# Two of eight ring units made by ScalarE from two loaded ones in a CIN-and-tower kernel

**Profile.** How to read it: one execution, slowest core, us unless ns; L and a number is a source line. 1 busy time by engine, 2 the same in 40 slices (tenths; PEclk the granted TensorE clock), 3 DMA queues, 4 the chain that set the end, 5 groups by cost and what they waited for, 6 DMA issues and landing times.

```text
span 396.3 us, 4405 instructions
## 1 busy us (share of the span) xinstructions
PE 334.4 (84%) x1722; PEld 138.2 (35%) x1722; DVE 310.7 (78%) x160; ACT 100.1 (25%) x188; POOL 289.4 (73%) x159
## 2 busy tenths in 40 slices
PE   4858076949995378999989995999999999998997
PEld 4757011313221022344324231353342335332435
DVE  6951148859994899997997999569989998995900
ACT  0001004050504132036203800163038006505102
POOL 5777787649797985888797979067728992499840
PEclk9897666987999579999999998999999999999999
DMA  6895999999999989999999799949999999800000
GB/s 148 208 263 154 240 250 250 234 225 263 280 243 242 246 208 254 261 256 281 252 252 244 194 254 253 262 117 246 239 239 243 244 246 251 201 0 1 2 0 0
DMA packets 43016, 81.69 MB, mean 206 GB/s; under 512 B 16339, under 2 KB 24800, under 8 KB 42930
## 3 DMA queue, kind: packets, MB, share of 16 engines
q1 hardware_dynamic: 24970, 75.11, 76.7%
q10 hardware_dynamic: 14346, 5.36, 5.6%
q0 software_dynamic: 3680, 0.95, 2.2%
HBM read 79.23 MB, written 5.35 MB: 213 GB/s over the span
## 4 chain that ended last, share of the span: by engine, by line
PE 46%; POOL 18%; DMA 13%; issue 9%; DVE 8%; SPq 4%; ACT 2%; ACTq 0%; DVEq 0%; POOLq 0%
PE y_ps L594 38%; DMA ring<-x_dram 11%; POOL pz L373 9%; POOL emb L353 9%; DVE z L408 4%; SPq L288 4%; DVE z L393 3%; PE m_ps L655 3%; PE m_ps L664 2%; PE m_ps L656 1%; DMA emb<-in_tbl,idx 1%; ACT x_ps L481 1%; DMA x_dram<-x0t 1%; PE m_ps L639 1%; DVE zin L422 1%
## 5 line engine op out<-in xcount | busy, mean ns | idle before, releaser
L408 DVE TENSOR_TENSOR z<-x_ps,ring 128x2048 f32<-128x2048 f32 x92 | 204.5, 2280 | 27.7 <-ACT x_ps L481 18.9
L373 POOL TENSOR_TENSOR pz<-xdup,ring 128x2048 f32<-128x2048 f32 x36 | 163.1, 4556 | 55.3 <-ACT xdup L481 41.4
L594 PE MATMUL y_ps<-z,wl 128*64 128x512 f32 x736 | 173.7, 612 | 14.0 <-DVE z L408 14.0
L353 POOL DMA_INDIRECT emb<-in_tbl,idx x115 | 125.4, 1091 | 37.2 <-issue 34.7
L594 PEld LDWEIGHTS y_ps<-z,wl 128*64 128x64 f32 x736 | 53.6, 141 | 122.0 <-issue 107.1
L393 DVE TENSOR_TENSOR z<-left,ring 128x2048 f32<-128x2048 f32 (+1 forms) x24 | 62.1, 2624 | 27.5 <-DMA ring<-x_dram 24.2
L594 PE MATMUL y_ps<-pz,wl 128*64 128x512 f32 x288 | 69.8, 606 | 7.8 <-POOL pz L373 7.8
L481 ACT ACTIVATE x_ps<-y_ps 64x512 f32<-64x512 f32 x64 | 36.5, 570 | 132.6 <-PE y_ps L594 132.1
L594 PE MATMUL y_ps<-z,w0s 128*64 128x512 f32 x160 | 43.0, 681 | 24.4 <-DVE z L393 24.4
L481 ACT ACTIVATE xdup<-y_ps 64x512 f32<-64x512 f32 x64 | 37.9, 592 | 1.0
L594 PEld LDWEIGHTS y_ps<-pz,wl 128*64 128x64 f32 x288 | 20.4, 139 | 50.3 <-issue 35.2
(11 more groups left out here) (44 smaller groups left out, 95.3 us busy)
## 6 DMA issues: line engine op xcount, KB each, us to landing
ring<-x_dram SPq DMA_DIRECT2D x128, 512.0 KB, 17.0
left<-x_dram SPq DMA_DIRECT2D x8, 512.0 KB, 9.9
x_dram<-x0t ACTq DMA_DIRECT2D x8, 256.0 KB, 8.7
emb<-in_tbl,idx POOLq DMA_INDIRECT x115
w_h<-in_L_rec_W ACTq DMA_DIRECT2D x2, 512.0 KB, 12.5
wl<-w_h SPq DMA_DIRECT2D x4, 256.0 KB
wt<-in_W_top SPq DMA_DIRECT2D x2, 384.0 KB, 6.6
w_h<-in_L_rec_W ACTq DMA_DIRECT2D x2, 336.0 KB, 15.1
```

Source lines behind the costliest of these rows:

```text
L353: pool.indirect_dma_start(out=emb[:, tile % 2, DIM * t:DIM * (t + 1)], out_offset=None, in_=tables[t], in_offset=bass.IndirectOffsetOnAxis ...
L373: pool.tensor_tensor(out=pz[:, unit.index % PZR, :, :], in0=xdup[:, source.spread, None, :].broadcast_to([P, UNIT, PC]), in1=ring[:, slot, ...
L408: dve.tensor_tensor(out=z[:, unit.index % ZR, :, :], in0=x_ps[:, source.spread, None, :].broadcast_to([P, UNIT, PC]), in1=ring[:, slot, :, ...
L594: op = pe.matmul(y_ps[HID * c:HID * (c + 1), bank, :], weights, products[:, CH * c:CH * (c + 1)], start=start, stop=stop)
```

**Timings so far.**

| | before |
|---|---|
| time, median of 3 runs | 391.97 us (391.59 to 392.94) |
| profiled execution, own time / span | 398.14 us / 396.3 us |
| PE (TensorE) busy | 334.4 us (84%) |
| DVE (VectorE) busy | 310.7 us (78%) |
| POOL (GpSimd) busy | 289.4 us (73%) |
| ACT (ScalarE) busy | 100.1 us (25%) |
| ring loads, L288 | 128 of 512 KB, 17.0 us to landing |
| all DMA | 81.69 MB |
| DMA share, 78 to 148 / 148 to 245 / 245 to 341 us | 1.02 / 1.00 / 0.97 |
| DMA share, 341 to 396 us | 0.07 |
| granted PE clock, 78 to 148 / 148 to 245 us | 0.83 / 0.99 |
| chain that ended last | PE 46%, POOL 18%, DMA 13%, issue 9%, DVE 8% |

**Reference program.**

```python
e = jnp.stack([tbl_f[ids[:, f]] for f in range(32)], axis=1)      # (512, 32, 16)
x0 = xk = e
for W in (W0, W1, W2):                                            # (32, 32 or 64, 64)
    xk = relu(einsum('bmd,bhd,mhk->bkd', x0, xk, W))
    outs.append(sum(xk, axis=2))                                  # (512, 64)
h = concatenate([concatenate(outs, axis=1), dense_ctx], axis=1)   # (512, 208)
h = maximum(h @ W_top1 + b_top1, 0)                               # 512 wide
h = maximum(h @ W_top2 + b_top2, 0)                               # 256 wide
y = h @ W_top3                                                    # (512, 1)
```

**Modification.** Unit u+4 of a pair holds, in the quarter n of the partitions (32 of them), the rows that unit u holds in quarter n+1, modulo 4. Units 6 and 7 are no longer loaded; ScalarE copies them from units 2 and 3 inside the ring, four instructions of 32x2048 f32 for a unit. VectorE and GpSimd wait for a semaphore of these copies instead of the load. The copies stand between the evacuations on ScalarE's stream; `store_x0`, `copy_x0`, `top1`, `top2`, `top3` and `dense` keep their order.

```diff
+TURN, QUARTER = 4, P // 4
+TURNED = (6, 7)
-LOAD_ORDER = (0, 2, 1, 3, 4, 5, 6, 7)
+LOAD_ORDER = (0, 2, 1, 3, 4, 5)
...
 def loads_of(p, u):
-    return 16 * UNIT * ((UNITS * p + u) // NU + 1)
+    return 16 * UNIT * sum((q, v) <= (p, u) and slot_of(q, v) == slot_of(p, u) for q in range(p + 1) for v in LOAD_ORDER)
+
+def turns_of(p, u):
+    return len(TURNED) * p + TURNED.index(u) + 1
...
-                        pool.wait_ge(unit_loaded[slot], loads_of(p, unit.pos))
+                        if unit.pos in TURNED:
+                            pool.wait_ge(turned, turns_of(p, unit.pos))
+                        else:
+                            pool.wait_ge(unit_loaded[slot], loads_of(p, unit.pos))
...                                           (the same for dve in layer_units)
+            def turn(p, u, lo=0, hi=TURN):
+                if lo == 0:
+                    act.wait_ge(unit_loaded[slot_of(p, u - TURN)], loads_of(p, u - TURN))
+                    before = UNITS * p + u - NU
+                    if before >= 0:
+                        old = JOBS[2, before // UNITS].units[before % UNITS]
+                        if old.on_pool:
+                            act.wait_ge(pz_made, old.index + 1)
+                        else:
+                            act.wait_ge(z_made, old.index + 1)
+                for n in range(lo, hi):
+                    from_ = (n + 1) % TURN
+                    op = act.activation(ring[QUARTER * n:QUARTER * (n + 1), slot_of(p, u), :, :],
+                                        ring[QUARTER * from_:QUARTER * (from_ + 1), slot_of(p, u - TURN), :, :], ACT.Copy)
+                if hi == TURN:
+                    op.then_inc(turned, 1)
...
             store_x0(0)
 
+            turn(0, 6)
             evac(0, 0)
+            turn(0, 7)
             for p in range(PAIRS - 2):
...
+                if p == 0:
+                    turn(1, 6)
                 evac(0, p + 1)
                 if p % 2 == 1 and t > 0:
                     top3(t)
+                if p > 0:
+                    turn(p + 1, 6)
+                turn(p + 1, 7, 0, 2)
                 evac(2, p)
+                turn(p + 1, 7, 2, TURN)
                 if p % 2 == 0:
                     dense(t)
             p, t = PAIRS - 2, TILES - 1
             evac(1, p)
             top1(t)
             evac(0, p + 1)
+            turn(p + 1, 6)
+            turn(p + 1, 7)
             dense(t)
             evac(1, p + 1)
             evac(2, p)
```

More of the change, by code:

```diff
@@ L249, in program @@
         left_loaded = sem("left_loaded")
+        turned = sem("turned")
         unit_loaded = [sem(f"unit_loaded{n}") for n in range(NU)]
@@ L404, in layer_units @@
                     slot = slot_of(p, unit.pos)
-                    dve.wait_ge(unit_loaded[slot], loads_of(p, unit.pos))
+                    if unit.pos in TURNED:
+                        dve.wait_ge(turned, turns_of(p, unit.pos))
+                    else:
+                        dve.wait_ge(unit_loaded[slot], loads_of(p, unit.pos))
                     if unit.index >= ZR:
```

**Estimate beforehand.** Loads bound the kernel up to about 148 us, then TensorE and GpSimd set the pace. 392.0 - 8 (gain) + 6.7 (wait for unit 7) + 0.5 (later sums) = 391.2 us, range 385.5 to 398.

**After the run.** The kernel now needs 2.3% more time.

The changed kernel takes 402.98 us (median of 10 runs, 401.83 to 405.69), the one before in the same sessions 394.89 us (10 runs, 391.59 to 402.83). The ratio is 1.023, 95% interval 1.018 to 1.028: slower, clear of noise, though the interval leaves open whether by 2%, and the time lies outside the range of the prediction. The profiled execution of the changed kernel took 401.44 us with a span of 399.6 us.

A forecast was written before the change was run, and what follows sets the result against it.

The forecast's parts named there:

- early gain: Pair 2, layer 0: VectorE some 14 us earlier with eight transfers fewer ahead; with GpSimd's waits and the start, 8 us gained.
- late price: Pair 7's end, 6.7 us for GpSimd's wait for unit 7, plus 0.5 us for later VectorE sums: 7.2 us.
- 6.7 us on the path that sets the end: Pair 7: copies end at 359.4 us, GpSimd wants unit 7 as third product at about 352.7 us; costs 6.7 us.
- 7.6 had been estimated: ScalarE's copies: 0.86 ns a column, about 1.9 us for 2048 columns, 7.6 us a unit, 122 us in all.
- 0.5 us, for sums that VectorE makes behind the half copy: Later sums in VectorE behind the half copy of unit 7 may cost another 0.5 us.
- waits of 6.5 us: GpSimd, from 129.6 up to 245 us: only 4.5 + 2.0 us of waits to give back.
- 392.0 us: Median time of the kernel before, from which the prediction subtracted the 8 us gain.
- about 1 us for the start: Start of the kernel: about 1 us gained, counted within the 8 us.

**Why the prediction was wrong.**

**The cause of the slowdown.** In pairs 5, 6 and 7 GpSimd takes unit 7 of layer 1 as its third product there, and ScalarE's copies of that unit end later than GpSimd wants it. In the changed kernel GpSimd waits 12.4 us for copies in three places (4.79, 0.67 and 6.97 us, in pairs 5, 6 and 7), and the stretch from layer 1 of pair 4 to layer 1 of pair 7 grows from 103.1 to 115.8 us. With the copies kept in pairs 0 to 4 and taken from pairs 5 to 7 that stretch was 103.1 us again and the kernel took 390.9 us, ratio to before 1.000 (0.991 to 1.010). With copies in pairs 5 to 7 alone it was 115.9 us, ratio 1.027 (1.012 to 1.041). The whole change had 1.023. This cause stands on the removal of the copies; what follows on the early gain is in part inference.

**The late price, mis-sized.** The prediction saw GpSimd's wait for unit 7 in pair 7 and put 6.7 us on the path that sets the end. GpSimd's wait was 6.97 us, and a unit's four copies took 7.67 us where 7.6 had been estimated, but the path lost 8.2 us. TensorE's side adds up to nearly that: it idled 6.25 us where before it had no pause, and its next eight matmuls took 3.68 instead of 1.89 us at the lower clock, a cost that the prediction put at nothing. For pairs 5 and 6 the prediction had 0.5 us, for sums that VectorE makes behind the half copy, and no wait of GpSimd. There ScalarE puts one and a half copied units (11.53 us) before the evacuation of layer 2 and half a unit (3.82 us) behind it; in pair 5 GpSimd stood 4.79 us for the end of that half, and its product then ran into VectorE's layer 0 and took 6.50 us. Together pairs 5 and 6 cost 4.5 us in this execution (12.7 less 8.2) and 2.9 us where pair 7 alone loaded all its units (106.0 less 103.1). The late price was 12.7 us, where the sum had 7.2; by the medians, 403.0 us for the whole change and 390.9 us without its copies in pairs 5 to 7, it was 12.1 us.

**The early gain, right for the profile and wrong for the median.** The prediction said that with fewer loads VectorE's layer 0 of pair 2 would be done before GpSimd's products, that GpSimd would lose its waits of 6.5 us, and that this gave 8 us in all. Against the profiled execution of before this held: layer 1 of pair 4 was evacuated 8.6 us earlier (256.6 to 248.0 us). The failing step was to subtract it from 392.0 us. It was read from an execution of 398.14 us that held a meeting of two engines: a layer-0 product of VectorE that takes 2.29 us lasted 10.04 us beside two GpSimd products. Where the two didn't meet, the stretch from layer 1 of pair 1 to layer 1 of pair 4 was shorter with all loads in place as well, 125.4 and 125.5 us in two kernels that make all loads up to pair 4, against 132.0 and 131.2 us in the two profiles of before, and 123.5 to 128.2 us in the four kernels with fewer loads. What the lighter early loads are worth in a typical execution the medians show only roughly. With copies in pairs 0 to 4 alone the kernel took 2.9 us less than before; with copies in pairs 5 to 7 alone it took 2.3 us more than with all of them; in both cases the ranges of the runs overlap. From the median of all ten executions of before, 394.9 us, with 12.7 us of late price and 0.8 us won at the end, the 403.0 us of the changed kernel leave an early gain of 3.8 us. By each of the three it is 2 to 4 us, at most half of the 8 us. Where it lies the profiles show: VectorE's waits for loads in layer 1 of pair 0. The stretch there between the evacuations of layer 0 and layer 1 was 24.0 to 28.0 us in the four profiles with all early loads and 22.1 us in the four with the lighter ones; the prediction had about 1 us for the start. From the profiled base the same sum would have been 398.1 - 8 + 7.2 = 397.3 us, 4 us under the 401.44 us of the changed kernel's profiled execution, which is the late price mis-sized by 5.5 us, less 0.6 us more in the early gain and 0.8 us won in the last stage.

**What held.** ScalarE's copies didn't slow VectorE's products: 2282 ns beside 2280. 122 us more of work in ScalarE, of which 76 us lie in pairs 0 to 4, cost nothing measurable there: without the late ones the ratio was 1.000. The Trainium skill, page "ScalarE: Activation LUTs", section "What ACT_TABLE_LOAD costs", gives 186 ns + 0.833 ns a column for an ACTIVATE with immediate scale and bias on a tile of 128 partitions, by estimate 1.89 us for 2048 columns; the trace has 1909 ns, on 32 partitions.

**What stays open.** No profile caught an execution of before at 390 us, so that such executions are free of the meeting is an inference: behind layer 1 of pair 1 every profile with the meeting took 270.9 or 271.7 us, and a span of 386.5 us, which was measured without a profile, would then need that evacuation at 115 us, while it started at 122.5 to 129.3 us in eight profiles. A wait added to the kernel before, to keep the two products apart, gave a ratio of 1.004 (0.997 to 1.010), the same within 2%, and in its profile it held nothing up, so how often the meeting occurs without a profile isn't settled, nor what it is worth there.

**What to carry to other kernels.**

Before subtracting a gain from a median, see whether the profiled execution is a typical one: a delay that the profile shows may be what it has above the median. Work put on an idle engine is free only where it ends before its reader comes; compute for each place in the stream the end of the new work against the reader's start, and include the places that look alike but have another reader (here the pairs in which GpSimd, not VectorE, takes the last unit). Where the new work is too long for its place, a change of its order may only move the wait to the other reader, as it did here (VectorE then waited 7.66 us in place of GpSimd's 6.97); taking it out of those places alone brought the time back.

**What the runs showed of the hardware.**

- A VectorE product of 128x1024 with both inputs in SBUF took 1.2 us alone and 10.45 us when it began 0.4 us before two GpSimd products, one behind the other, that read SBUF (8.95 us together); one of 128x2048 took 10.04 us instead of 2.29. Products with one input in PSUM took 2.27 to 2.32 us throughout the profiles of before and of the changed kernel.
- GpSimd's issues of indirect gathers took 0.94 to 1.27 us wherever none of VectorE's layer-0 products, which have both inputs in SBUF, ran beside them (762 issues in eight profiles). Of those that met such a product many took 1.8 to 3.0 us, and four took 5.45 to 5.59 us.
- After 6.25 and 5.65 us of idle time TensorE's next eight matmuls took 3.68 us instead of 1.89 in both cases, and the eight behind them 2.81 and 2.24 us where later groups took 1.88. So a group of eight took 1.79 us more at the lower of its two clock levels (1.2 and 2.4 GHz). The mean granted clock of those stretches was 0.86 (345 to 364 us) and 0.80 (345 to 362 us).
